# Two tables for the message adds, the destinations' x rows made by one-hot products on TensorE, and another order of stores on SyncE

### What does this kernel compute?

```python
# x: 50000 x 64, src and dst: 50000 ids each, sorted by dst; edge_attr_32: 50000 x 32
h = x
for _ in range(10):                                   # ten steps of propagation
    agg = segment_sum(h[src] * edge_weight[:, None], dst, 50000)
    h = 0.9 * agg + 0.1 * x
x = layernorm(x + h)

# graph network; each mlp is two layers of layernorm(relu(x @ W + b)) * g + beta, widths 128 and 64
s, r, e = concat(src, dst), concat(dst, src), concat(edges, edges)
messages = mlp_msg(concat(x[s], e))                   # x[src] and x[dst] of every edge
aggr = segment_sum(messages, r, 50000)                # sums by dst and sums by src
h = mlp_self(x)
y = mlp_node(h + eps * h + aggr)
return layernorm(x + y)
```

### What does the change do?

The destinations' gathers on GpSimd are dropped. As the edges are sorted by destination, the tiles of 128 edges and the tiles of 128 nodes are walked together in 784 steps: ScalarE reads the offsets of a step from DRAM into registers, loads a tile of x and the destinations of 128 edges to all partitions, VectorE makes a one-hot matrix, TensorE multiplies it by the tile of x, VectorE adds the product to the sum of the step before (or starts anew), and ScalarE stores the sum to dst_x, one store after the other. The steps stand in passes 2 to 9, one beside each chunk. There are two tables of message sums, filled with zeros during pass 0; even columns are added to one, odd columns to the other, each add waiting for the one before in its own table, and in the node stage GpSimd adds the second table's rows to those of the first by an accumulating DMA. In the self stage SyncE stores x1 one round earlier, ahead of its wait for the round's gathers.

```diff
-    aggr_src = dram("aggr_src", [NP + P, D])
+    aggr_src = [dram(f"aggr_src{h}", [NP + P, D]) for h in range(2)]
...
@@ -397,10 +417,6 @@
                     sp.wait_ge(scanned, T * s + U * (2 * i + b) + CH * (c + 1))
                     sp.dma_start(run_g[table][:, ds((2 * i + b) * U + c * CH, CH), :],
                                  sums[b][:, c * CH:(c + 1) * CH, :]).then_inc(sums_stored[b][c], 16)
-
-            for g in range(GROUPS):
-                sp.wait_ge(dst_got[g % 2], 16 * U * (g // 2 + 1))
-                sp.dma_start(dstx_g[:, g * U:(g + 1) * U, :], got[g % 2][:, :, :]).then_inc(dst_stored[g % 2], 16)
...
@@ -441,6 +457,14 @@
                     sp.dma_start(idx[b][:, :], line(in_rows)[:, b * U:(b + 1) * U]).then_inc(idx_loaded[b], 16)
                 if isinstance(s, int) and s == 1:
+                    sp.wait_ge(steps_made, 4)
+                    for table, t in ((step_edges, step_i), (step_nodes, step_j)):
+                        sp.dma_start(table.rearrange("(c p) -> p c", p=P), t[:, :]).then_inc(steps_kept, 16)
+                    for h in range(2):
+                        sp.dma_start(step_at[h][0, :].rearrange("(c p) -> p c", p=P), step_ij[h][:, :]).then_inc(steps_kept, 16)
+                    sp.wait_ge(steps_kept, 16 * 5)
+                    sp.dma_start(step_edge[:, :], step_edges[0:STEPS].partition_broadcast(P)).then_inc(steps_loaded, 16)
+                    sp.dma_start(step_node[:, :], step_nodes[0:STEPS].partition_broadcast(P)).then_inc(steps_loaded, 16)
                     for g in range(GROUPS):
...
@@ -465,10 +489,10 @@
             sp.wait_ge(before_kept, GROUPS + 1)
             sp.dma_start(line(add_rows), add_row_t[:, :]).then_inc(copied, 16)
-            sp.wait_ge(copied, 16 * (5 + 5 + 3 + 1))
+            sp.wait_ge(copied, 16 * (5 + 5 + 4 + 1))
             for b in range(2):
                 sp.wait_ge(src_stored[b], 16 * PAIRS)
-                sp.wait_ge(dst_stored[b], 16 * PAIRS)
+            sp.wait_ge(step_stored, 16 * (STEPS + 2))
             sp.wait_ge(scanned, T * K_STEPS)
...
@@ -520,12 +545,13 @@
                     if later(r, 2):
                         sp.wait_ge(ln_step, LN * (ROUNDS + r - 2) + 1)
                     sp.dma_start(e_agg[b], xp_g[:, nodes(r), :]).then_inc(self_loaded[b], 16)
+                y = r - 1
+                if live(y, NROUNDS):
+                    sp.wait_ge(ln_step, LN * (ROUNDS + y + 1))
+                    sp.dma_start(x1_g[:, nodes(y), :], e_x[1 - b]).then_inc(x1_stored[1 - b], 16)
+                if live(r, NROUNDS):
                     sp.wait_ge(e_gathered[b], 8 * NS * Q * (r - b + 2))
                     sp.dma_start(nsum_g[:, nodes(r), :], e_got[b][:, :, D:2 * D]).then_inc(sums_kept[b], 16)
-                y = r - 2
-                if live(y, NROUNDS):
-                    sp.wait_ge(ln_step, LN * (ROUNDS + y + 1))
-                    sp.dma_start(x1_g[:, nodes(y), :], e_x[b]).then_inc(x1_stored[b], 16)
                 y = r - 5
...
@@ -537,13 +563,15 @@
                 sp.wait_ge(self_stored[b], n)
                 sp.wait_ge(x1_stored[b], n)
                 sp.wait_ge(sums_kept[b], n)
-            sp.wait_ge(adds_done, 16 * T)
+            for h in range(2):
+                sp.wait_ge(adds_done[h], 8 * T)
             def node_round(r, b):
                 if live(r, NROUNDS):
                     if later(r, 2):
                         sp.wait_ge(e_step, 2 * (r - 1))
-                    for t, a in ((e_agg, agg_g), (e_sum, nsum_g), (e_self, self_g)):
+                    sp.dma_start(e_agg[b], agg_g[0][:, nodes(r), :]).then_inc(self_loaded[b], 16)
+                    for t, a in ((e_sum, nsum_g), (e_self, self_g)):
                         sp.dma_start(t[b], a[:, nodes(r), :]).then_inc(e_loaded[b], 16)
...
@@ -664,25 +693,16 @@
                         pool.wait_ge(scanned, T * s + U * (2 * i + b - 1))
                         gather_group(table, s, i, b)
-            pool.wait_ge(first_ready, 3)
-            for g in range(GROUPS):
-                b = g % 2
-                if g >= 2:
-                    pool.wait_ge(dst_stored[b], 16 * (g // 2))
-                for t in range(U):
-                    pool.indirect_dma_start(got[b][:, t, :], None, A["x"][:, :],
-                                            OFF(ap=dst_row_t[:, g * U + t:g * U + t + 1], axis=0)).then_inc(dst_got[b], 16)
+            pool.wait_ge(first_ready, 1)
             for g in range(GROUPS):
                 if g >= 2:
                     pool.wait_ge(scanned, U * (g - 1))
                     pool.wait_ge(src_stored[g % 2], 16 * (g // 2))
-                else:
-                    pool.wait_ge(dst_stored[g], 16 * PAIRS)
...
@@ -713,13 +733,13 @@
                     if live(y, ROUNDS):
                         pool.wait_ge(dsum_ready, y + 1)
                         pool.wait_ge(m_add_loaded[o], 8 * (y - o + 2))
-                        if isinstance(y, int) and y == 0 and t == 0:
-                            pool.wait_ge(zeroed, 16 * GROUPS)
+                        if isinstance(y, int) and y == 0 and t < 2:
+                            pool.wait_ge(zeroed, 16 * 2 * GROUPS)
                         else:
-                            pool.wait_ge(adds_done, 16 * (Q * y + t))
+                            pool.wait_ge(adds_done[t % 2], 8 * (Q * y + t - t % 2))
                         passed()
-                        pool.indirect_dma_start(aggr_src[:, :], OFF(ap=m_add[o][:, t:t + 1], axis=0),
-                                                dsum[o][:, t, :], None, compute_op=ALU.add).then_inc(adds_done, 16)
+                        pool.indirect_dma_start(aggr_src[t % 2][:, :], OFF(ap=m_add[o][:, t:t + 1], axis=0),
+                                                dsum[o][:, t, :], None, compute_op=ALU.add).then_inc(adds_done[t % 2], 16)
             rounds(pool, ROUNDS, LEAD_M, M_TAIL, msg_round)
...
@@ -742,6 +762,13 @@
                                             OFF(ap=e_idx[b][:, t:t + 1], axis=0)).then_inc(e_gathered[b], 16)
             rounds(pool, NROUNDS, LEAD_N, 0, self_gathers)
+
+            def second_sums(r, b):
+                pool.wait_ge(self_loaded[b], 16 * ((NROUNDS + 1 - b) // 2) + 8 * (r - b + 2))
+                passed()
+                pool.dma_start(e_agg[b], agg_g[1][:, nodes(r), :], accum_op=ALU.add).then_inc(e_added[b], 16)
+
+            rounds(pool, NROUNDS, LEAD_N, 0, second_sums)
         @program.scalar
...
@@ -785,26 +812,66 @@
                     for c in range(look, upto):
                         load_look(c)
                     look = upto
+                for h in range(2):
+                    act.dma_start(agg_g[h][:, g * U:(g + 1) * U, :], zeros[:, :].unsqueeze(1).to_broadcast([P, U, D])).then_inc(zeroed, 16)
                 act.wait_ge(scaled, CHUNKS * (g + 1))
             for c in range(look, LOOKS):
                 load_look(c)
-            act.wait_ge(const_zeros, 1)
-            for g in range(GROUPS):
-                if g:
-                    act.wait_ge(zeroed, 16 * g)
-                act.dma_start(agg_g[:, g * U:(g + 1) * U, :], zeros[:, :].unsqueeze(1).to_broadcast([P, U, D])).then_inc(zeroed, 16)
             act.wait_ge(weights_step, 4)
+            act.wait_ge(steps_kept, 16 * 5)
+
+            def step_at_edge(k):
+
+                return act.value_load(step_at[0][:, ds(k, 1)], min_val=0, max_val=LAST_TILE * P)
+
+            def step_at_node(k):
+
+                return act.value_load(step_at[1][:, ds(k, 1)], min_val=0, max_val=LAST_TILE * P)
+
+            def load_step(k, h):
+
+                edge, node = step_at_edge(k), step_at_node(k)
+                act.wait_ge(step_mm, k + 1)
+                act.sem_inc(passed_by, 1)
+                act.dma_start(step_x[h], xp[ds(node, P), :]).then_inc(step_loaded[h], 16)
+                act.dma_start(step_dst[h][:, :], dst_vals[ds(edge, P)].partition_broadcast(P)).then_inc(step_loaded[h], 16)
+
+            def store_step(k, h):
+
+                edge = step_at_edge(k)
+                act.wait_ge(step_added, k + 3)
+                act.wait_ge(step_stored, 16 * (k + 2))
+                act.sem_inc(passed_by, 1)
+                act.dma_start(dst_x[ds(edge, P), :], step_sum[h][:, :]).then_inc(step_stored, 16)
+
+            act.wait_ge(x_copied, 16 * X_PARTS)
+            act.wait_ge(copied, 16 * (5 + 5 + 4))
+            act.sem_inc(step_stored, 32)
+            for k in range(4):
+                load_step(k, k % 2)
+                if k >= 3:
+                    store_step(k - 3, (k - 3) % 2)
+            STEPS_9 = CHUNKS * GROUPS
+            with act.Fori(2, (STEPS - STEPS_9) // 2) as i:
+                for h in range(2):
+                    load_step(2 * i + h, h)
+                    store_step(2 * i + h - 3, 1 - h)
             s = K_STEPS - 1
             for g in range(GROUPS):
                 b = g % 2
                 for c in range(CHUNKS):
```

(128 more changed lines are left out.)

20 lines of the change are left out of this document (11 added, 9 removed).

### What does the profiler show before the change?

One profiled execution on the slowest core, in us unless ns is written; L12 is line 12 of the kernel. 1 busy time (PEld: TensorE's weight loads), 2 busy tenths in 40 slices (PEclk: granted clock), 3 DMA queues, 4 the chain that ended last, 5 costly groups with the idle time before them and its releaser, 6 DMA issues. The chain is left out here.

```text
span 8763.4 us, 79134 instructions
## 1 busy us (share of the span) xinstructions
PE 2735.0 (31%) x11026; PEld 1994.3 (23%) x11026; DVE 4485.3 (51%) x13287; ACT 1277.2 (15%) x3140; POOL 5590.1 (64%) x5523
## 2 busy tenths in 40 slices
PE   0046531000000000000000012467777763555787
PEld 0011100000000000000000011356666662444676
DVE  0059665333333333333333356666767663555688
ACT  0000000000000000000000012333333331333344
POOL 6777777777777777777777777566666664444000
PEclk9998555555555555555555555565655565555555
DMA  2124335222222222222222222334434332333333
GB/s 87 51 74 140 92 66 115 50 52 51 52 51 52 55 51 53 49 52 51 52 51 52 56 47 56 62 62 63 65 63 63 63 54 57 92 89 92 105 116 100
DMA packets 892214, 592.24 MB, mean 68 GB/s; under 512 B 600564, under 2 KB 752724, under 8 KB 891598
## 3 DMA queue, kind: packets, MB, share of 16 engines
q0 software_dynamic: 221168, 193.42, 15.0%
q1 hardware_dynamic: 612488, 351.89, 13.8%
q10 hardware_dynamic: 58390, 45.38, 1.8%
HBM read 331.21 MB, written 278.15 MB: 70 GB/s over the span
## 5 line engine op out<-in xcount | busy, mean ns | idle before, releaser
L644 POOL DMA_INDIRECT got<-run_sums,idx x3528 | 3351.7, 950 | 1093.8 <-issue 1080.1
L1143 DVE TENSOR_TENSOR got<-got,weight 128x256 f32<-128x256 f32 x882 | 375.2, 425 | 1862.3 <-DMA got<-run_sums,idx 1861.7
L1073 DVE SCALAR_TENSOR_TENSOR sums<-sums,same,got 128x64 f32<-128x64 f32 x3528 | 1008.2, 286 | 528.8 <-DVE got L1145 171.6
L1519 PE MATMUL ps<-sums,carry_sel 128*128 128x64 f32 x20 | 6.9, 447 | 3655.8 <-DVE sums L1073 3655.8
L721 POOL DMA_INDIRECT aggr_src<-xw,m_add x392 | 640.9, 1635 | 505.3 <-DMA aggr_src<-xw,m_add 441.0
L1519 PEld LDWEIGHTS ps<-sums,carry_sel 128*128 128x128 f32 x20 | 5.0, 311 | 3658.9 <-DVE sums L1073 2152.3
L806 ACT ACTIVATE late<-sums,end 128x64 f32<-128x64 f32 x392 | 104.2, 336 | 4896.1 <-DVE sums L1073 4896.1
L741 POOL DMA_INDIRECT xw<-totals,e_idx x392 | 399.4, 1019 | 439.9 <-DVE xw L1364 178.1
L1606 PEld LDWEIGHTS ps<-mean_h,xw 128*128 128x128 f32 x3136 | 608.3, 297 | 146.9 <-issue 146.9
L1606 PE MATMUL ps<-mean_h,xw 128*128 128x1 f32 x3136 | 616.6, 327 | 0.0
L711 POOL DMA_INDIRECT xw<-run_sums,m_src x392 | 408.2, 1041 | 164.0 <-issue 144.6
(11 more groups left out here) (221 smaller groups left out, 6712.1 us busy)
## 6 DMA issues: line engine op xcount, KB each, us to landing
run_sums<-sums SPq DMA_DIRECT2D x882, 128.0 KB, 2.1
got<-run_sums,idx POOLq DMA_INDIRECT x3528, 2.6
totals<-xw SPq DMA_DIRECT2D x196, 128.0 KB, 2.0
dst_x<-got SPq DMA_DIRECT2D x14, 896.0 KB, 3.7
src_x<-got SPq DMA_DIRECT2D x14, 896.0 KB, 3.7
late<-src_hi_rows ACTq DMA_DIRECT2D x28, 448.0 KB, 3.8
aggr_src<-zeros ACTq DMA_DIRECT2D x14, 896.0 KB, 5.9
run_sums<-late SPq DMA_DIRECT2D x98, 128.0 KB, 2.2
```

The costliest lines, as they stand in the source:

```text
L644: pool.indirect_dma_start(got[b][:, t, :], None, table, OFF(ap=idx[b][:, t:t + 1], axis=0)).then_inc(gathered[b][t // CH], 16)
L1073: V.scalar_tensor_tensor(sums[b][:, t, :], prev, same[:, ds(g * U + t, 1)], rows_s[:, t - c * CH, :], ALU.mult, ALU.add).then_inc(scanned, 1)
L1143: V.tensor_tensor(rows_c, rows_c, bc(step_weight[:, at], D), ALU.mult).then_inc(scaled, 1)
```

### How fast was the old version?

| what | us |
|---|---|
| median of 3 runs | 8779.32 |
| lowest, highest | 8766.82, 8782.0 |
| profiled execution, its own time | 8765.19 |
| its span | 8763.4 |
| busy in the span: GpSimd, VectorE, TensorE, ScalarE | 5590.1, 4485.3, 2735.0, 1277.2 |
| gathers of the destinations, L673: busy, idle before them | 370.7, 149.3 |
| gathers of the nine passes, L644: busy, idle before them | 3351.7, 1093.8 |
| message adds, L721: busy, idle before them | 640.9, 505.3 |
| gathers of the self stage, L741: busy, idle before them | 399.4, 439.9 |

### What was predicted before the run?

The prediction took GpSimd to bound the kernel up to the node stage, the other engines waiting for it. Its terms summed as 8779 - 515 - 130 - 30 + 25 = 8129 us, given as 8130 us, between 7970 and 8330 us.

### Did it help?

Run time went up by 25.4%.

The changed kernel takes 11008.21 us, median of 4 runs (11004.53 to 11013.71), beside 8776.31 us of the kernel before (here the median of 4 runs): a ratio of 1.2545, 95% interval 1.2523 to 1.2567. It is slower by a quarter. The page of the kernel after: engines, ScalarE's busy tenths, then groups (busy, mean ns of one | idle before, releaser).

What follows compares the result with a forecast made beforehand.

Steps and rivals of the forecast that it cites:

- Both should fit: Passes: 0.5 us of VectorE and ScalarE's three register reads, two loads and a store fit beside each chunk of 5.04 us.
- The rival that was named: ScalarE's serial register reads and stores take 6 us a step, 784 steps give back 750 us: near 8880 us; chance 0.06.
- The gathers taken out: Ahead of pass 0: the destinations' gathers on GpSimd, with VectorE idle through them, go; 515 us saved.
- The adds in two tables: Message stage: GpSimd's 441 us of waits for the add before vanish, only partly from the path; 130 us saved over 98 rounds.
- SyncE's order: Self stage: the store of x1 leaves the chain between rounds' gathers, about 0.65 us in 49 rounds; 30 us saved.
- everything given back: Ends of the passes, last three serial stores and the second table's loads in the node stage cost about 25 us.

### Why was the prediction wrong?

**The main cause.** The forecast was 8130 us, and the time is 11008 us, because the one-hot steps that replace the destinations' gathers were taken to fit beside the passes' gathers. In a loop, a step takes ScalarE's queue 8.56 us on average (5868.7 us in passes 2 to 8 over 686 steps), where the four gathers of GpSimd that it stands beside take 5.04 us. More than half of the 8.56 us are three register reads from a table in DRAM, each a load of a pointer (1.03 us) and a load of the value (0.63 to 0.71 us). VectorE waits in its own order for the step's store, its scans come late, GpSimd finds its two buffers taken, and all engines go at ScalarE's pace. With the offsets counted instead of read, and everything else left, these passes fell from 5869 to 3553 us (3518 before the change); with the steps written out, which leaves the reads but drops the pointer loads, to 3550 us. The span grew by 2241 us: 2350 us here and 497 us in pass 9, for a second reason below, less the 606 us that the other stages give back. The 4039 us that VectorE waits for DMA stores are this cause's shadow: a store lands 1.7 us after its issue, and with every serial store in place and no reads VectorE waited 427 us for stores instead.

**The step that failed.** "Both should fit": the prediction set about 0.5 us of VectorE and "three register reads, two loads and a store" of ScalarE beside a chunk of 5.04 us without a price for the read. The kernel before has no such read, so no row of it bore on the price, and the word "should" carried 784 steps. Measured, the step took 8.56 us of ScalarE's queue instead of fitting into 5.04 us, and 5.1 us of it are the six loads of its three reads. The Trainium skill's page DMA: Bandwidth & Descriptors, section Latency and other measured facts, gives a floor of about 600 ns for a tensor_load. By it alone three reads would have been an estimated 1.8 us and the step would have fitted; the values, at 0.46 us written out and 0.63 us in the loop, are near it, the first of them below it, and the measurement decides. The pointer load of 1.03 us comes on top, as a second load. The right question was how many loads one read with a computed place makes.

**The rival that was named.** The strongest way to a slower kernel that the prediction saw was the right one, ScalarE's serial chain of reads and stores above the chunk's 5.04 us, but at 6 us a step and a chance of 0.06. It measured 8.56 us in the loop. The sum of that rival, 8880 us, priced the 98 steps of pass 9 like all others, and there it is not the reads alone that set the pace.

**A second cost that was not seen.** In pass 9 the steps are written out and their reads are short, yet the pass took 1004 us instead of 507. There ScalarE has another duty, to mask each chunk's ends after VectorE's scan, and the store that VectorE's next sum waits for stands behind it: one turn of the ring is 8.35 us a chunk, and with the changes between groups of 7 chunks, 20.5 us each, the pass comes to 10.2 us a chunk. With the masks moved behind the next step's loads and store the pass took 595 us. The prediction looked at how much work a chunk holds for each engine, and not at who waits for whom in which order.

**The gathers taken out.** 515 us were expected, and the kernel reaches the end of pass 1 484 us earlier. The mechanism is right: VectorE waited idly for pass 0's first rows while the destinations were gathered. But the term took the 520 us that GpSimd spent on those gathers, and VectorE's own wait was 495.6 us; the end of pass 0 now comes 494.3 us earlier (at 556.6 us for 1050.9). Pass 1, where VectorE now also makes the tables of the steps, takes 515.9 us for 505.5. In the kernel that keeps the gathers and has the zero fills in pass 0, the end of pass 0 came 7.7 us later than before the change and pass 1 took 4.3 us more; the rest of pass 1's growth was not tried apart.

**The adds in two tables.** 130 us were expected and 80 us measured (89 us with the two tables and no steps). The prediction said that the waits for the add before would vanish from GpSimd without the stage falling by as much, and that held: idle time before the adds went from 505.3 to 132.9 us, but the idle time before the stage's own gathers rose from 164.0 to 457.8 us, 314.2 us of it for TensorE's transposes. That a round is bound by TensorE, VectorE and ScalarE, which wait for each other, fits this; no run varied it. VectorE's row once a round, in the changed kernel:

```profile
8740.93 0.69 DVE L1432 TENSOR_TENSOR xw<-ps,m_val 128x512 f32<-128x512 f32 x1 [2.38 <-issue]
...
8758.47 0.69 DVE L1432 TENSOR_TENSOR xw<-ps,m_val 128x512 f32<-128x512 f32 x1 [2.41 <-PE ps L1753]
8773.31 0.69 DVE L1432 TENSOR_TENSOR xw<-ps,m_val 128x512 f32<-128x512 f32 x1 [2.38 <-issue]
```

Rounds last 17.5 or 14.8 us, as the two lengths before did (17.3 and 14.8), and the mean granted clock stayed (0.59 for 0.60). What was mis-sized is the gain of a round. The forecast took an average of 16.8 us before and, with 130 us over 98 rounds, some 1.3 us off it; by the starts of this row, the first 94 rounds averaged 16.6 us and now average 16.4, which is 25 us for all of them. Before, 30 of 97 rounds lasted between 15.0 and 17.2 us; now 3 do, and more last 14.8 us (36 for 11), but also more last over 17.2 us. The rest came at the stage's end, which the forecast did not count: 18 us in the last three rounds and 36 us between the last of these rows and the end (25.0 us for 61.3), where GpSimd has only adds left. The last adds, before and after:

```profile
7299.98 1.56 POOL L721 DMA_INDIRECT aggr_src<-xw,m_add  x1 [2.53 <-DMA aggr_src<-xw,m_add]
7303.95 1.55 POOL L721 DMA_INDIRECT aggr_src<-xw,m_add  x1 [2.41 <-DMA aggr_src<-xw,m_add]
```

```profile
9585.32 1.56 POOL L741 DMA_INDIRECT aggr_src<-xw,m_add  x1 [0.31 <-issue]
9587.45 1.56 POOL L741 DMA_INDIRECT aggr_src<-xw,m_add  x1 [0.58 <-issue]
```

They come 4.0 us apart with one table, each waiting for the one before, and 2.1 us apart with two. Here the adds had set the pace, and the second table took that wait away.

**SyncE's order.** 30 us were expected, and the self stage's gathers span 795.4 us (9593.3 to 10388.7) where they spanned 835.6 us: 40 us. The store of x1 now goes out in the middle of the gathers, and VectorE starts when they have landed:

```profile
9800.66 0.36 SPq L551 DMA_DIRECT2D x<-xw  x1
...
9811.00 0.69 DVE L1481 SCALAR_TENSOR_TENSOR xw<-xw 128x512 f32<-128x512 f32 x1 [5.25 <-DMA xw<-totals,e_idx]
...
9815.30 0.94 POOL L761 DMA_INDIRECT xw<-totals,e_idx  x1 [6.24 <-DMA e_idx<-first_of]
```

The gap between two rounds' gathers is 6.24 us instead of 6.96: one issue slot, as forecast. Over the stage GpSimd's idle time before these gathers fell by 30.4 us (439.9 to 409.5), which is the term of the forecast; the other 10 us are the gathers themselves (399.4 to 389.2 us busy), which was not forecast. The node stage did not change: from the last gather of the self stage to the end 616 us for 618. The accumulating loads cost nothing there.

**What the forecast was worth without its mistake.** With the steps written out and pass 9 reordered the same idea takes 8282 us, inside the range that was given (7970 to 8330 us), 152 us above its centre. That is another kernel than the one forecast, so it says what the idea is worth and does not bear out the forecast. In the spans, 88 us of pass 9 and 33 us of passes 2 to 8 stand against the 25 us that had been counted for everything given back; the message stage is 76 us shorter and not 130, and the gathers taken out give 485 us and not 515.

### What carries over to other kernels?

Count work moved to an "idle" engine by its queue, not by its busy share: register loads and DMA issues count as no busy time, and ScalarE, with none in passes 2 to 8, set the pace there. Price one step of a new serial chain (every register read, its pointer, every issue and wait) against the period it must hide in before multiplying by 784; offsets that are counted, or read at constant places, cost little here, while a read whose place depended on a loop's counter cost two loads. Then ask where in its engine's order each wait stands, since of the 497 us that pass 9 lost another order of the same work gave 406 back. And when a wait is put down to a DMA, compare issue with landing first: here the store landed in 1.7 us, and it was its issue that was late.

### What was not expected of the hardware?

A register read from DRAM on ScalarE's queue took 0.46 us when its place was constant, and 1.03 us for the pointer plus 0.63 to 0.71 us for the value when its place came from a loop's register: over three times as much for the same word. In the step that was read, none of these loads overlapped with another of the same queue.
